# Running a bias product over 65 rows of the array instead of 2

### What does this kernel compute?

```python
combine = zeros(N, E).at[arange(N)[:, None], re].set(rw)   # two weights per token
out = tokens
for e in range(E):
    h = gelu(tokens @ w1[e] + b1[e])
    y = h @ w2[e] + b2[e]                                   # b2 is the second bias
    out = out + combine[:, e:e + 1] * y
```

### What does the change do?

The matrix of ones and the bias table get 65 partitions instead of 2. Rows 2 to 64 of the ones are zero (memset to 0, then rows 0 and 1 to 1). Rows 2 to 64 of the table are zeroed by one DMA from a tile of zeros, issued ahead of the copies that fill rows 0 and 1, and TensorE waits for it before the first chunk. The product's columns and its place in the order are unchanged; its operands are named as a whole, so it runs over 65 partitions.

```diff
-        both = sb("both", [2, P], F32R)
+        BIAS_ROWS = 65
+        both = sb("both", [BIAS_ROWS, P], F32R)
...
-        b2_pairs = sb("b2_pairs", [2, CLASSES * RECORD], F32R)
+        b2_pairs = sb("b2_pairs", [BIAS_ROWS, CLASSES * RECORD], F32R)
...
             sp.wait_ge(b2_step, 4)
             sp.wait_ge(ring_dve, dve_read.of(GROUPS, "O"))
+            zeros = b2_pairs[2:BIAS_ROWS, :].bitcast(F32).rearrange("p (k r) -> p k r", r=RECORD // 2)
+            sp.dma_start(zeros, blank[2:BIAS_ROWS, 0:RECORD // 2].unsqueeze(1).broadcast_to([BIAS_ROWS - 2, 2 * CLASSES, RECORD // 2])
+                         ).then_inc(b2_zeros_in, 16)
             for a in range(EXPERTS - 1):
                 first, n = pairs_from(a)
-                records = b2_pairs[:, first * RECORD:(first + n) * RECORD].bitcast(F32).rearrange("p (k r) -> p k r", r=RECORD)
+                records = b2_pairs[0:2, first * RECORD:(first + n) * RECORD].bitcast(F32).rearrange("p (k r) -> p k r", r=RECORD)
...
-                nc.gpsimd.memset(both[:, :].bitcast(F32), 1.0).then_inc(const_step, 1)
+                nc.gpsimd.memset(both[:, :].bitcast(F32), 0.0).then_inc(const_step, 1)
...
+                nc.gpsimd.memset(both[0:2, :].bitcast(F32), 1.0).then_inc(const_step, 1)
...
             pe.wait_ge(b2_pairs_in, 16 * PAIR_DMAS)
+            pe.wait_ge(b2_zeros_in, 16)
```

More of the change, by code:

```diff
@@ L216, in metaformer_block @@
         wqkvg_in, small_in, wo_in, router_in = sem("wqkvg_in"), sem("small_in"), sem("wo_in"), sem("router_in")
-        b2_in, w1_in, w2_in, b2_pairs_in = sem("b2_in"), sem("w1_in"), sem("w2_in"), sem("b2_pairs_in")
+        b2_in, w1_in, w2_in, b2_pairs_in, b2_zeros_in = sem("b2_in"), sem("w1_in"), sem("w2_in"), sem("b2_pairs_in"), sem("b2_zeros_in")
         x_in = [sem("x_in_even"), sem("x_in_odd")]
@@ L418, in late_constants @@
                                         pattern=[[1, P]], channel_multiplier=-1).then_inc(const_step, 1)
+                nc.gpsimd.memset(both[0:2, :].bitcast(F32), 1.0).then_inc(const_step, 1)
                 for k in (4, 2):
                     nc.gpsimd.memset(keep[k][:, :].rearrange("p (k c) -> p k c", c=k * COLS)[:, :, 0:1], 0.0).then_inc(const_step, 1)
-                n += EXPERTS + CLASSES + 2 + 3
+                n += EXPERTS + CLASSES + 2 + 4
                 pool.wait_ge(const_step, n)
```

### Where does the old version spend its time?

How to read it: one execution, slowest core, us unless ns; L and a number is a source line. 1 busy time by engine, 2 the same in 40 slices (tenths; PEclk the granted TensorE clock), 3 DMA queues, 4 the chain that set the end, 5 groups by cost and what they waited for, 6 DMA issues and landing times.

```text
span 1007.2 us, 25100 instructions
## 1 busy us (share of the span) xinstructions
PE 867.6 (86%) x8805; PEld 682.9 (68%) x8805; DVE 729.7 (72%) x1993; ACT 617.3 (61%) x1451; POOL 606.2 (60%) x696
## 2 busy tenths in 40 slices
PE   3788888889899989999999999897507999999996
PEld 2466666667677767777777777676405888888885
DVE  5666755767586888888888888977663677766674
ACT  2455555556476667766766666566215777777774
POOL 5433363333847558767776776586374666666665
PEclk9989888889798999999999999999657999999999
DMA  3555565655455544443453453345312333333320
GB/s 87 116 129 131 132 135 129 128 119 130 121 130 135 144 110 111 117 119 96 107 139 86 107 137 98 86 103 154 89 52 73 90 89 92 90 91 89 83 66 18
DMA packets 104490, 107.15 MB, mean 106 GB/s; under 512 B 15704, under 2 KB 71543, under 8 KB 104368
## 3 DMA queue, kind: packets, MB, share of 16 engines
q1 hardware_dynamic: 74512, 77.66, 32.2%
q0 software_dynamic: 9056, 17.14, 5.4%
q10 hardware_dynamic: 20800, 10.75, 5.3%
HBM read 27.15 MB, written 29.43 MB: 56 GB/s over the span
## 4 chain that ended last, share of the span: by engine, by line
PE 46%; DVE 17%; POOL 8%; SPq 8%; issue 7%; ACT 6%; DMA 6%; ACTq 1%; POOLq 0%
PE bank L1370 8%; SPq L305 7%; PE bank L1359 6%; DMA stack<-max_t 5%; PE bank L1366 4%; PE bank L1145 4%; PE bank L1138 4%; PE bank L1153 3%; POOL placed L479 3%; PE bank L1109 3%; PE bank L1201 3%; PE bank L1156 3%; POOL out_dram L514 2%; PE bank L1111 2%; PE bank L1110 2%
## 5 line engine op out<-in xcount | busy, mean ns | idle before, releaser
L787 DVE TENSOR_REDUCE row_max<-bank 128x8 bf16<-128x1024 f32 x128 | 156.1, 1219 | 80.7 <-PE bank L1138 80.6
L514 POOL DMA_INDIRECT out_dram<-result,rows_in x155 | 152.3, 983 | 90.7 <-issue 75.8
L444 POOL TENSOR_TENSOR rstd<-var_eps,pow_half 128x8 f32<-128x8 f32 (+1 forms) x36 | 55.0, 1528 | 251.1 <-DVE var_eps L758 230.0
L566 ACT ACTIVATE prob<-bank 128x1024 f32<-128x1024 f32 x128 | 131.1, 1024 | 100.9 <-PE bank L1145 100.5
L479 POOL DMA_INDIRECT placed<-payload,row_of x128 | 128.4, 1003 | 36.8 <-issue 36.5
L684 ACT ACTIVATE act_h<-bank,pair_w 128x128 f32<-128x128 f32 x310 | 96.8, 363 | 52.9 <-PE bank L1359 52.9
L539 ACT ACTIVATE qk_parts<-bank 128x512 bf16<-128x512 f32 x128 | 76.6, 598 | 85.7 <-PE bank L1111 83.0
L782 DVE TENSOR_TENSOR qk_parts<-bank,qk_parts 128x512 bf16<-128x512 f32 x128 | 87.6, 684 | 41.3 <-ACT qk_parts L539 33.8
L1145 PE MATMUL bank<-stack 97*128 97x128 bf16 x1024 | 84.2, 229 | 31.3 <-DMA stack<-max_t 31.2
L1370 PE MATMUL bank<-w_pairs,act_h 128*128 x620 | 110.8, 301 | 0.0
L1085 DVE SCALAR_TENSOR_TENSOR half_sum<-bank,rows_in,kept 128x128 f32<-128x128 f32 x155 | 54.3, 351 | 73.8 <-PE bank L1370 72.4
(11 more groups left out here) (154 smaller groups left out, 2032.5 us busy)
## 6 DMA issues: line engine op xcount, KB each, us to landing
stack<-qk_parts SPq DMA_DIRECT2D x384, 128.0 KB
rows_in<-placed SPq DMA_DIRECT2D x155, 66.5 KB, 1.9
placed<-blank ACTq DMA_DIRECT2D x15, 665.0 KB, 7.0
xres<-in_x_dram SPq DMA_DIRECT2D x32, 256.0 KB, 2.7
out_dram<-result,rows_in POOLq DMA_INDIRECT x155
placed<-payload,row_of POOLq DMA_INDIRECT x128, 3.0
w_pairs<-in_L_ffn_w_dram SPq DMA_DIRECT2D x4, 448.0 KB, 5.5
w_pairs<-in_L_ffn_w_dram SPq DMA_DIRECT2D x4, 384.0 KB, 5.4
```

The costliest lines, as they stand in the source:

```text
L514: nc.gpsimd.indirect_dma_start(out_rows, bass.IndirectOffsetOnAxis(ap=rows_in[:, t % RING_IN, NUMBER:ROW].bitcast(I32), axis=0), result[:, ...
L566: nc.scalar.activation(prob[:, c % 2], score_exp, ACT.Exp, scale=SCALE).then_inc(prob_ready, 1)
L787: nc.vector.tensor_reduce(row_max[:, c, :], score_max, AX_X, ALU.max).then_inc(max_done, 1)
```

### How long did it take before?

| what | value |
|---|---|
| time, median of 3 runs | 1011.54 us (1009.37 to 1016.0) |
| profiled execution: its time / its span | 1008.96 us / 1007.2 us |
| granted TensorE clock, mean | 0.932 |
| TensorE busy (weight loads) | 867.6 us (682.9 us) |
| VectorE / ScalarE / GpSimd busy | 729.7 / 617.3 / 606.2 us |
| 840 to 900 us: TensorE, VectorE, ScalarE, GpSimd busy | 60.00, 42.47, 46.57, 39.28 us; clock 1.00 |
| bias product L1366, one weight load / one matmul, median | 181 ns / 379 ns, x155 |
| idle before weight loads of L1366 | 25.6 us in 152 places |
| last copy into the bias table issued | 730.04 us |
| first chunk's rows start to load | 760.50 us |
| queue of SyncE (q1) | 74512 packets, 77.66 MB, 32.2% of 16 engines |

### What did the forecast say?

It took TensorE to bound the chunk stage, with GpSimd taking over after the change: a chunk falls from 1.50 to 1.28 us, 0.22 us times 153 chunks, 34 us, nothing charged for the fill. Forecast 978 us, range 966 to 994.

### What happened to the run time?

The edit saved 2.9% of the run time.

The changed kernel takes 984.03 us (median of 4 runs, 979.87 to 984.77) against 1012.84 us for the kernel before in the same series: a ratio of 0.971 (95% interval 0.966 to 0.975), about 29 us less. The profiled execution took 984.71 us, its span is 983.0 us. Ratios here are taken from the fast executions alone and not from the medians printed beside them, so the two can differ in the third digit.

What follows compares the result with a forecast made beforehand.

Steps and rivals of the forecast that it cites:

- changing height: At the bias product in the chunk stage: the array empties when its tile height changes, on both sides; 65 rows avoid this.
- TensorE's round: TensorE's work per chunk: 128-row products 0.44 + 0.11 + 0.44 us plus bias 0.11 to 0.22, so 1.10 to 1.21 instead of 1.50.
- set the pace before that: In the chunk stage GpSimd takes over as the limit, at 0.98 us per scatter and 1.28 us with the gap.
- a chunk at 1.28 us and the gain at 34 us: Chunk stage: a chunk goes from 1.50 to 1.28 us, 0.22 us times 153 chunks, 34 us.
- charged nothing for the zero fill: Fill ahead of the bias copies: no cost, as the queue has 30 us between last bias copy and first chunk load.
- The estimate behind it, 15 us: Zero fill, 1.8 MB in 3,528 pieces: about 15 us at 0.07 us of one DMA engine per packet, on 16 engines.
- The strongest way to no gain: Idle time at the bias product not from tile height, and fill delays placing of rows by some 10 us: 1022 us.

### Why was the prediction right, and which term was too large?

**The cause of the gain.** In the chunk stage TensorE ran one bias product over 2 rows between products over 128, and each round lost 0.39 us around it. The gain hangs on the number of rows of that product. The proof is one row of zeros: with the product over 64 of the 65 rows, everything else as in the changed kernel, the time is that of the kernel before (ratio 1.001, interval 0.997 to 1.005); with 65 it is 0.971. So 2 and 64 rows behave alike and 65 rows behave as full height. Of the 0.39 us, 0.28 us lie between the transpose and the second product (0.51 us before, 0.23 us after), and 0.11 us in the second product's first weight load, which could not hide (0.55 us for its four records before, 0.44 us after). That the array empties when its tile height changes is the reading of this. The Trainium skill, page "TensorEngine Tiling (Array Packing)", section "Tiling Modes", lists 64-row and 32-row modes beside the full 128 rows and says that changing the mode, not just the tile, drains the TensorE. The traces agree, with a step between 64 and 65 rows and a loss on both sides of the product; the mode of the array itself is in no trace.

**The prediction laid the lost time to changing height, and not to the 2-row product itself.** Right. When the 2-row product was issued twice in a row, the second copy added 0.22 us at half clock, so about 0.11 us at the full one, and not another 0.3 us or more.

**It let TensorE's round fall from 1.50 to between 1.10 and 1.21 us.** Right: 1.12 us where nothing else held it.

**It let GpSimd's scatter, one per chunk, set the pace before that.** Right, and this is why 0.38 us less on TensorE became 0.19 us less per chunk. In the changed kernel GpSimd's scatter and the gap before it take 0.99 + 0.33 = 1.32 us on average, and a chunk 1.31 us. With half of the scatters left out the stage fell by another 19.0 us, to 1.17 us per chunk; with TensorE's 65-row bias product doubled the pace stayed at 1.31 us.

**It put a chunk at 1.28 us and the gain at 34 us.** This is the term that was mis-sized. The chunk takes 1.31 us on average, and the stage is 28.9 us shorter (246.7 to 217.8 us). The 1.28 us were 0.98 us for a scatter and 0.30 us for the gap, the shortest that the trace shows, and both are a little longer on average (0.99 and 0.33 us). In 24 of 137 places from 780 to 960 us the gap ends on a result that was still missing, and is 9.9 / 24 = 0.41 us; in the same stretch VectorE waits 29.8 us in 29 places until the buffers of earlier scatters are free. A floor read from the best case was taken as the mean. That the ring of four result buffers turns a late landing into a late scatter is read from these waits and was not tried.

**It charged nothing for the zero fill.** Right: with the fill kept and the product back on 2 rows the kernel took as long as before (ratio 1.001). From the fill's issue to the first load of rows the changed kernel took 38.8 us, and the kernel before took 39.1 us from its first bias copy. The estimate behind it, 15 us, came near by luck. It took 0.07 us of an engine per packet and 16 engines; from 728 to 740 us of the changed kernel the queue had

```profile
q1 hardware_dynamic: 2637, 1.36, 48.9%
```

(packets, MB, share of 16 engines), which is 7.8 engines' time and 0.036 us per packet. Half the engines and half the time per packet cancel: the copy behind the fill was held for 13.2 us, and the 3,528 pieces took about 17 us. It was nearer to harm than the prediction said: filling 62 partitions instead of 63 held the queue for 72.7 us, and that kernel, whose product ran over 64 rows and so had no gain either, was 5% slower than the one before.

**The strongest way to no gain** was that the idle time had another source and the fill delayed the placing. Neither held: before the bias load TensorE was idle for 25.6 us in 152 places before the change and for 7.0 us in 16 places after it, and the fill delayed nothing, by the two times above.

### What carries over to other kernels?

Look for a weight load with idle time before it that no other engine explains, at a product over few rows between products over 128. Padding it with zero rows to 65 removed the loss here, and its matmul took no longer for it (median 365 ns instead of 379), while 64 rows left all of the loss. Before counting such a gain, find the next engine's pace per round, and take its mean with its waits rather than its shortest round. A padding fill belongs in slack time, and its partition count can decide how long its queue is held: 13.2 us with 63 partitions here, 72.7 us with 62.

### What did the runs show of the hardware?

**The clock can stay down under a TensorE that is always busy.** With the 2-row product doubled, TensorE was busy 60.00 of every 60 us, and the granted clock stayed at 0.50 (1.2 GHz) from 780 to 1020 us, in a stage that took 466 us instead of 247. All four executions took 1225 to 1231 us. The kernel before, with one such product per chunk, began the stage at the same level, and its clock rose after its first bias product, between 767.5 and 768 us. Doubling the 65-row product left the clock at 1.00. The Trainium skill, page "TensorE: Matmul & The Clock Gate", section "What's actually happening", says that "the default state is throttled, and activity releases the throttle". The kernel before agrees; with the doubled product the clock stayed down although the profile shows TensorE as busy throughout. Why is open: no run varied the share of 2-row products further.

**A DMA's time can hang on its partition count.** 1777.8 KB over 63 partitions held the queue for 13.2 us, 1749.6 KB over 62 partitions for 72.7 us. From 728 to 740 us of the first, and from 765 to 794 us of the second, the queue had (packets, MB, share of 16 engines):

```profile
q1 hardware_dynamic: 2637, 1.36, 48.9%
...
q1 hardware_dynamic: 1776, 0.92, 14.9%
```

That is the time of 7.8 engines with 63 partitions and of 2.4 engines with 62. The Trainium skill, page "DMA: Bandwidth & Descriptors", section "Why a DMA increments its semaphore by 16 and not by 1", says that such a DMA runs on the largest number of engines, at most 16, that divides the slowest dimension of both its sides. By that rule it is 9 engines for 63 and 2 for 62, or 7 against 31 partitions per engine, a factor of 4.4 (an estimate); the traces show a factor of 5.5 in the time for which the queue was held, and of 3.3 in the engines' time. The trace agrees in kind, not in the exact numbers.
